# The final step of a graph network's last layer, moved from VectorE to ScalarE and GpSimd for three of four graphs

## The chip, the cores and the metric

One Trainium2 chip; the kernel runs on 8 of its cores, each with four of the 32 graphs, and the cores exchange nothing. The time is the device time of the slowest core in microseconds; lower is better.

## The reference

Four graph layers, each x = x + layer(relu(layernorm(x)), adj), on 32 graphs of 256 nodes with 256 features. Layer 0 weights the values by a softmax over nodes, layer 1 is attention with 8 heads, layer 2 a mean over neighbours, and layer 3, whose end the change touches, is

```
alpha = A * exp(leaky_relu(sj + si + ab))          # 256 x 256 for each graph
T = alpha / rowsum(alpha)
H = X W0 + T (X W1) + T T (X W2) + biases
x = x + relu(H)                                    # the final step
```

computed as `y1 = T(X W2) + X W1`, `H = T y1 + X W0 + bias`.

## The kernel before

A core's four graphs (0 to 3) run through the same steps, interleaved. A table `DUE` gives each step of each graph a place in one plan, sorted by these numbers; each engine walks through the plan and issues, in that order, the steps that are its own. `OWNER` says by a letter for each instance whether VectorE (V), ScalarE (S) or GpSimd (G) has a step. Each engine runs its queue in order, so a step that waits holds back all behind it. Waits are on semaphores that the step before increments. A 256x256 matrix lies in SBUF as two halves of 128 rows.

Products are made exact by splitting the operands in a high and a low part (`_hi`, `_lo`); TensorE first takes the passes on the high parts (`_mm`), then those on the low ones (`_ml`; for `hid` one for each output half, `hid_m0` and `hid_m1`).

The steps of layer 3 at the end of the plan, for a graph g:

- `xw2`, `xw1`, `xw0` (TensorE): X times the three weights. `xw0` and `xw1` are taken from PSUM by ScalarE (L586, L576); `xw0_bias` adds a row (VectorE's L599, two instructions).
- `e_bias` (VectorE, L868), `edge_mm` (TensorE), `e_relu` (ScalarE, L568) and `e_exp` (ScalarE, L573): the attention scores. `alpha` (two SBUF inputs; VectorE L876 or GpSimd L381) multiplies by the adjacency, `alpha_hi` and `alpha_lo` split it (VectorE L831, L879; GpSimd L381).
- `y1_mm`, `y1_ml` (TensorE), `a_inv` (VectorE, L886 and L887), `y1` (VectorE, L636), `y1_hi`, `y1_lo`.
- `hid_mm`, `hid_m0`, `hid_m1` (TensorE), and for each half `hid` (VectorE, L903): PSUM times 1/rowsum plus `v_rows`, to `spare`.
- `x_out` for each half (VectorE, L908): `x_even = max(spare, 0) + x_odd`, and `store` (SP, L363): 128 KB to memory.

A wait at the end of SP's queue holds the program until all eight stores have landed. Part 1 comes before part 0 in graphs 0 and 1. The last steps of ScalarE's queue, in order, are `e_exp` 2, `xt3_hi` 3, `xw1` 2, `xw0` 1, `xw2_hi` 3, `e_relu` 3, `e_exp` 3, `xw1` 3, `xw0` 2, `y1_hi` 3, `xw0` 3; of GpSimd's, `alpha` 2, `y1_lo` 1, `alpha_lo` 2, `y1_lo` 2.

Of the kernel before, what the change touches and what calls it, by code (L numbers as in the profile page):

```python
# [7 lines left out]
ALU = mybir.AluOpType  # L8
ACT = mybir.ActivationFunctionType
AX_XY = mybir.AxisListType.XY  # L10

P = 128
# [9 lines left out]

ROW_RING = 6
COL_RING = 8

# [58 lines left out]
    "store": (11581, 11448, 11994, 11960, 12790, 12823, 12936, 12970),  # L84
}

# [3 lines left out]
    "qk0": "SSSS", "x1_bias": "GGGG", "norm1": "SVSG", "q1": "SVVS", "k1": "VVVS", "v1": "VVVV",  # L91
    "pt": "SSVSSVSSVVVSVSSVSSVVSSSVVSVSVVSS", "s_wide": "GGGG", "r": "VSSV", "c_hi": "VVVS", "c_lo": "GGVV",
    "x2_bias": "GGGG", "norm2": "GVGS", "norm3": "GVGG", "alpha": "VVGV", "alpha_hi": "SSVV", "alpha_lo": "GGGV",
    "xw1": "SSSS", "y1_hi": "VVVS", "y1_lo": "VGGV", "xw0": "SSSS", "xw0_bias": "GVVV",
}

# [21 lines left out]

EACH = {"edge_dots": 3, "v0_hi": 2, "v0_lo": 2, "masked": HEADS, "neg": HEADS, "exp": HEADS, "heads_turn": HEADS, "pt": HEADS, "scores": 2, "context": 2,
        "hid": 2, "x_out": 2, "store": 2}
W_NAMES = ("q1", "k1", "v1", "o1", "n2", "h2", "h1", "h0")

# [36 lines left out]
def graph_layers_kernel(nc, x, adj, w_qk0, w_v0, w_q1, b_q1, w_k1, b_k1, w_v1, b_v1, w_o1, b_o1,  # L162
# [14 lines left out]
    with ExitStack() as ctx:  # L177
        def sb(name, shape, dt=F32):
            return ctx.enter_context(nc.sbuf_tensor(name, shape, dt))

        def sem(name):
            return ctx.enter_context(nc.semaphore(name))
# [4 lines left out]
        x_even = sb("x_even", [P, G, NT, D])  # L187
        x_odd = sb("x_odd", [P, G, NT, D])
        spare = sb("spare", [P, G, 2, NT, N])
# [6 lines left out]
        v_rows = sb("v_rows", [P, G, NT, D])  # L196
        heads = sb("heads", [P, ROW_RING + COL_RING, NT * N])
        p_rows, p_cols = heads[:, 0:ROW_RING, :], heads[:, ROW_RING:, :]
# [52 lines left out]
        s_stored = sem("s_stored")  # L251
# [8 lines left out]
        for _, name, g, part in PLAN:  # L260
            owner = OWNER[name][place(name, g, part)] if name in OWNER else ""
            if name.startswith("load") or name == "store":
                continue
            step = ONCE.get(name, name)
            for own, shared in SHARED.items():
                step = step.replace(own, shared)
            if (step, owner) not in signals:
                signals[step, owner] = [sem(f"s_{step}{owner}"), 0]
            signals[step, owner][1] += 1
            counts[name, g, part] = signals[step, owner][0], signals[step, owner][1]  # L270

        def done(step, g, part=0):
            return counts[step, g, part]
# [9 lines left out]
        def signal(step, g, part=0):  # L283
            return counts[step, g, part][0]
# [9 lines left out]
        def halves(step, g, width):  # L294
            at = FIRST_BANK[step][g]
            if step in WIDE:
                return work[:, at:at + 2, 0:width]
            return work[:, at, :].rearrange("p (t n) -> p t n", t=2)[:, :, 0:width]

        def whole(step, g, part=0):  # L300
            return work[:, FIRST_BANK[step][place(step, g, part) if step == "heads_turn" else g], :]
# [19 lines left out]
        def col_slot(g, h):  # L321
            return p_cols[:, (g * H + h) % COL_RING]

# [8 lines left out]
        @block.sync  # L332
        def _(sp):
            def row(ap):
                return ap.rearrange("(o n) -> o n", o=1)

            for _, step, g, h in PLAN:
                if step == "load_x" and g == 0:
                    sp.dma_start(x_even[:, 0, 0], x[0, 0:P, :]).then_inc(s_x[0], 16)
                    sp.dma_start(x_even[:, 0, 1], x[0, P:N, :]).then_inc(s_x_rest, 16)  # L340
                elif step == "load_x":
                    sp.dma_start(x_even[:, g], x[g].rearrange("(t p) d -> p t d", p=P)).then_inc(s_x[g], 16)
                if step == "load_adj":
                    sp.dma_start(adj_n[:, g], adj[g].rearrange("(t p) d -> p t d", p=P)).then_inc(s_adj[g], 16)
                if step == "load_wqk":
                    sp.dma_start(w_qk[:, :, :], w_qk0.rearrange("(k p) n -> p k n", p=P)).then_inc(s_wqk, 16)
                if step == "load_v0":
                    sp.dma_start(v0_in[:, g, :], w_v0[g * P:(g + 1) * P, :]).then_inc(s_v0[g], 16)
                if step == "load_w":
                    sp.dma_start(early[g], w_src[W_NAMES[g]].rearrange("(k p) n -> p k n", p=P)).then_inc(s_weights[g], 16)  # L350
                if step == "load_bqk":
                    for n, src in enumerate((b_q1, b_k1, b_v1)):
                        sp.dma_start(bias_in[KT * n:KT * (n + 1), :], src.rearrange("(k p) -> k p", p=P))\
                            .then_inc(s_bias_in, 16)
                if step == "load_rows":
                    for dst, src in ((bo_in[:, :], row(b_o1)), (b2_in[:, :], row(b2)), (bk_in[:, :], b_k3[:, :]),
                                     (a_in[:, :], a_w3.rearrange("n u -> u n")), (bv_in[:, :], row(b_v3)), (ab_in[:, :], row(a_b3))):
                        sp.dma_start(dst, src).then_inc(s_rows_in, 16)
                if step == "load_edge":
                    sp.dma_start(w_v[:, :, :], w_v3.rearrange("(k p) n -> p k n", p=P)).then_inc(s_edge_in, 16)  # L360
                if step == "store":
                    sp.wait_ge(*done("x_out", g, h))
                    sp.dma_start(out[g, h * P:(h + 1) * P, :], x_even[:, g, h]).then_inc(s_stored, 16)  # L363
            sp.wait_ge(s_stored, 16 * 2 * G)

        @block.gpsimd
        def _(pool):
# [6 lines left out]
            def add_row(dst, src, row, done_at):  # L374
                for r in range(NT):
                    last = nc.gpsimd.tensor_tensor(dst[:, r, :], src[:, r, :], row[:, :], ALU.add)
                last.then_inc(done_at, 1)

            def by_half(dst, a, b, op, done_at):
                for r in range(NT):  # L380
                    last = nc.gpsimd.tensor_tensor(dst[:, r, :], a[:, r, :], b[:, r, :], op)  # L381
                last.then_inc(done_at, 1)
# [3 lines left out]
            def then(ins):  # L386
                made[0] += 1
                ins.then_inc(s_pool_made, 1)
                pool.wait_ge(s_pool_made, made[0])

            for _, step, g, h in PLAN:
                if step in OWNER and owned(step, g, h) != "G":
                    continue
# [66 lines left out]
                if step == "y1_lo":  # L460
                    pool.wait_ge(*done("y1_hi", g))
                    by_half(left_hl[:, g, 1, :, 0:D], spare[:, g, 1], left_hl[:, g, 0, :, 0:D].bitcast(F32), ALU.subtract,
                            signal(step, g))
                if step == "xw0_bias":
                    pool.wait_ge(*done("tail_rows", 0))
                    pool.wait_ge(*done("xw0", g))
                    add_row(v_rows[:, g], v_rows[:, g], bk_row, signal(step, g))

        @block.scalar
        def _(act):  # L470
            for _, step, g, h in PLAN:
# [65 lines left out]
                if step == "pt":  # L537
                    at = g * H + h
                    act.wait_ge(*done("heads_turn", g, h))
                    if at >= COL_RING:  # L540
                        act.wait_ge(*done("context", (at - COL_RING) // H, (at - COL_RING) % H // STRIPS))
                    if 5 <= at < 8:
# [18 lines left out]
                if step == "xw2_hi":  # L561
                    act.wait_ge(*done("e_bias", g))
                    nc.scalar.activation(left_hl[:, g, 0, :, 0:D], halves("xw2_mm", g, D), ACT.Copy)\
                        .then_inc(signal(step, g), 1)
                if step == "e_relu":
                    act.wait_ge(*done("edge_mm", g))
                    for r in range(NT):
                        last = nc.scalar.activation(spare[:, g, 1, r], whole("edge_mm", g)[:, 0:N], ACT.Prelu,  # L568
                                                    bias=e_bias[:, g, r, 0:1], alpha=0.2)
                    last.then_inc(signal(step, g), 1)  # L570
# [18 lines left out]
        def _(dve):  # L589
# [59 lines left out]
            for _, step, g, h in PLAN:  # L649
# [151 lines left out]
                if step == "pt":  # L801
                    at = g * H + h
                    dve.wait_ge(*done("heads_turn", g, h))
                    if at >= COL_RING:
                        dve.wait_ge(*done("context", (at - COL_RING) // H, (at - COL_RING) % H // STRIPS))
                    if 5 <= at < 8:
# [336 lines left out]
```

## Time and profile before

| | |
|---|---|
| median of 3 runs | 142.3 us (141.91 to 142.7) |
| profiled execution | 141.58 us, span 139.8 us on core 5; the other cores 138.0 to 138.8 |
| busy | TensorE 94%, VectorE 86%, ScalarE 64%, GpSimd 54% of the span |
| VectorE, 126 to 130 us | 3.93 of 4.00 us busy |
| last VectorE work of the kernel | ends at 137.49 us |

The span runs from the first to the last instruction of a core; the time also holds what lies around it. An engine's busy share is an average; what a change is worth is read from the chain of waits, which goes back from the last instruction to what released each step.

### The profile page before, as it was taken

To read this page: it belongs to the slowest core of one execution; us is meant where nothing else is said; L and a number is where in the kernel's file an instruction comes from. 1 tells how busy PE (TensorE), PEld (TensorE's weight loads), DVE (VectorE), ACT (ScalarE), POOL (GpSimd) and SP (SyncE) were. 2 spreads that over 40 slices of the span, in tenths; PEclk is the share of its full clock that TensorE was granted. 3 is DMA by queue.
4 is the path that set the end of the run, shared out by engine and by line. 5 is a ranking of instruction groups with operands and counts; after the bars stand their busy time and mean duration, and the time that the engine had idled before them with its cause. 6 is when DMAs were issued, how large, how long until landed. Compare 5 with 4: busy or idle time off the path is not lost.

```text
span 139.8 us, 3419 instructions; the slowest of 8 cores (138.0 to 139.8 us)
## 1 busy us (share of the span) xinstructions
PE 130.9 (94%) x1129; PEld 117.2 (84%) x1129; DVE 120.5 (86%) x413; ACT 88.9 (64%) x247; POOL 75.3 (54%) x154
## 2 busy tenths in 40 slices
PE   5849899999999999999999999999999999999980
PEld 5849697699889878799589987789799999999980
DVE  2538789999999986989999899798898797989893
ACT  3403669844448895999699998587492771644420
POOL 2324997996974335252664455728338937951300
PEclk9977999999999999999999999999999999999998
DMA  4699970000000000000000000000000000022004
GB/s 107 166 256 294 312 257 7 0 0 0 2 7 0 0 7 0 0 5 0 0 5 0 2 2 5 0 0 5 0 0 0 0 5 2 0 75 80 0 0 150
DMA packets 6396, 6.12 MB, mean 44 GB/s; under 512 B 479, under 2 KB 6379, under 8 KB 6380
## 3 DMA queue, kind: packets, MB, share of 16 engines
q1 hardware_dynamic: 6380, 5.91, 14.4%
q8 instruction: 9, 0.15, 0.5%
q14 instruction: 7, 0.06, 0.1%
HBM read 4.86 MB, written 1.05 MB: 42 GB/s over the span
## 4 chain that ended last, share of the span: by engine, by line
PE 80%; DVE 5%; DMA 4%; POOL 3%; issue 2%; ACT 2%; SPq 2%; DVEq 0%
PE work L930 49%; PE work L916 13%; PE work L1043 5%; DMA adj_n<-in_adj 4%; PE work L1058 3%; PE work L1031 3%; DVE heads L797 2%; PE work L946 1%; POOL rstd L417 1%; PE work L1066 1%; ACT heads L534 1%; POOL spare L431 1%; PE work L984 1%; DVE heads L808 1%; PE work L995 1%
## 5 line engine op out<-in xcount | busy, mean ns | idle before, releaser
L534 ACT ACTIVATE heads<-heads,s_neg 128x256 f32<-128x256 f32 x64 | 31.7, 502 | 3.5 <-POOL s_neg L408 3.5
L797 DVE CUSTOM_DVE_ANT_0 heads<-work,adj_n 128x256 f32<-128x256 f32 x64 | 23.6, 417 | 1.7 <-PE work L1043 1.2
L930 PE MATMUL work<-w_h,xt_hl 128*128 128x256 f32 (+1 forms) x144 | 19.8, 284 | 0.0
L916 PE MATMUL work<-ident,heads 128*128 128x128 f32 x128 | 18.4, 275 | 0.5 <-ACT heads L534 0.5
L408 POOL TENSOR_SCALAR s_neg<-s_top 128x2 f32<-128x2 f32 x32 | 7.0, 222 | 21.0 <-DVE s_top L797 21.0
L930 PEld LDWEIGHTS work<-w_h,xt_hl 128*128 128x128 f32 x144 | 18.0, 189 | 0.1
L930 PE MATMUL work<-w_v,xt_hl 128*128 128x384 f32 (+1 forms) x96 | 17.4, 329 | 0.2 <-ACT xt_hl L498 0.2
L916 PEld LDWEIGHTS work<-ident,heads 128*128 128x128 f32 x128 | 14.2, 140 | 2.8 <-issue 1.7
L930 PEld LDWEIGHTS work<-w_v,xt_hl 128*128 128x128 f32 x96 | 15.0, 199 | 1.2 <-ACT adj_t L502 0.8
L930 PE MATMUL work<-left_hl,adj_hl 128*128 128x258 f32 (+1 forms) x96 | 13.3, 284 | 0.0
L544 ACT ACTIVATE heads<-work 128x512 f32<-128x512 f32 x18 | 10.2, 590 | 3.9 <-PE work L916 3.9
L417 POOL TENSOR_TENSOR rstd<-var_eps,half 128x2 f32<-128x2 f32 x16 | 12.0, 748 | 1.3
L534 ACT ACTIVATION_READ_ACCUMULATOR heads<-heads,s_neg 128x1 f32 x64 | 12.3, 193 | 0.0
L930 PEld LDWEIGHTS work<-left_hl,adj_hl 128*128 128x128 f32 x96 | 12.2, 189 | 0.0
L498 ACT ACTIVATE xt_hl<-work 128x512 fp32r<-128x512 f32 x12 | 7.2, 597 | 5.1 <-PE work L916 5.1
L416 POOL TENSOR_SCALAR var_eps<-moments 128x2 f32<-128x2 f32 x16 | 3.9, 245 | 10.9 <-DVE moments L708 10.1
L808 DVE COPY heads<-work 128x512 f32<-128x512 f32 x14 | 9.3, 684 | 0.4 <-PE work L916 0.4
L1043 PE MATMUL work<-k_cols,q_cols 32*128 32x256 f32 x128 | 9.2, 400 | 0.0
L703 DVE BATCH_NORM_STATS2 stats<-x_odd 128x6 f32<-128x256 f32 x24 | 8.9, 413 | 0.1
L724 DVE SCALAR_TENSOR_TENSOR xt_hl<-work,xt_hl 128x512 fp32r<-128x512 f32 x12 | 8.2, 681 | 0.1
L1058 PE MATMUL work<-heads,v_rows 128*32 128x256 f32 x128 | 8.2, 384 | 0.0
L381 POOL TENSOR_TENSOR left_hl<-spare,left_hl 128x256 fp32r<-128x256 f32 x8 | 5.5, 708 | 4.5 <-DVE left_hl L834 4.4
(151 smaller groups left out, 312.0 us busy)
## 6 DMA issues: line engine op xcount, KB each, us to landing
adj_n<-in_adj SPq DMA_DIRECT2D x4, 256.0 KB, 7.0
heads<-in_L_gnn_Wk SPq DMA_DIRECT2D x4, 256.0 KB, 6.1
out_x<-x_even SPq DMA_DIRECT2D x8, 128.0 KB, 1.8
x_even<-in_x SPq DMA_DIRECT2D x3, 256.0 KB, 6.4
x_even<-in_x SPq DMA_DIRECT2D x2, 128.0 KB, 2.1
heads<-in_L_gnn_W_v SPq DMA_DIRECT2D x2, 128.0 KB, 3.7
heads<-in_L_gnn_Wq SPq DMA_DIRECT2D x1, 256.0 KB, 6.5
heads<-in_L_gnn_Wv SPq DMA_DIRECT2D x1, 256.0 KB, 7.7
```

The source lines that it names most:

```text
L417: last = nc.gpsimd.tensor_tensor(rstd[:, g, n], var_eps[:, g, n], half[:, :], ALU.pow)
L498: nc.scalar.activation(flat(xt_hl[:, g, 0]), whole(f"turn{n}", g), ACT.Relu)\
L534: last = nc.scalar.activation(row_slot(g, h)[:, at], row_slot(g, h)[:, at], ACT.Exp, bias=s_neg[:, g, h, r:r + 1], accum_out=s_sum[:, g, r ...
L544: nc.scalar.activation(col_slot(g, h), whole("heads_turn", g, h), ACT.Copy).then_inc(signal(step, g, h), 1)
L703: last = nc.vector.bn_stats(stats[:, g, r], x_in(n, g)[:, r])
L724: nc.vector.scalar_tensor_tensor(out=flat(xt_hl[:, g, 1]), in0=whole(f"turn{n}", g), scalar=0.0, in1=flat(xt_hl[:, g, 0]).bitcast(F32), op ...
L797: last = nc.vector.tensor_tensor_reduce(row_slot(g, h)[:, r * N:(r + 1) * N], scores_ps(g, h)[:, r * N:(r + 1) * N], adj_n[:, g, r, :], SC ...
L808: nc.vector.tensor_copy(col_slot(g, h), whole("heads_turn", g, h)).then_inc(signal(step, g, h), 1)
L916: last = nc.tensor.transpose(dst[:, k * 256 + r * P:k * 256 + (r + 1) * P], src(r, k), ident[:, :])
L930: last = nc.tensor.matmul(dst[:, r], lhs(p, k, r), rhs(q, k, r), start=begins, stop=ends)
L1043: last = nc.tensor.matmul(scores_ps(g, h * STRIPS + i)[:, r * N:(r + 1) * N], q_cols[at, g % 2, h, r * P:(r + 1) * P], k_cols[at, g % 2, h ...
L1058: last = nc.tensor.matmul(halves("context", g, N)[i * HD:(i + 1) * HD, h], v_rows[:, g, k, head * HD:(head + 1) * HD], col_slot(g, head)[: ...
```

## The change

For graphs 0 to 2 the final step becomes two: `x_relu` on ScalarE, in place on `spare`, and `x_out` as a sum on GpSimd. Graph 3 stays as it was. The stores of graph 2 are issued by ScalarE, at the end of its queue; the others stay on SP. In ScalarE's queue `x_relu` stands behind `e_exp` 2 (graph 0, half 1), behind `xw1` 2 (graph 0, half 0), behind `e_relu` 3 (graph 1, both) and behind `xw0` 3 (graph 2, both). In GpSimd's, `x_out` stands ahead of `y1_lo` 1 (graph 0, half 1), behind it (graph 0, half 0), behind `alpha_lo` 2 (graph 1) and behind `y1_lo` 2 (graph 2).

```diff
+ACT_STORES = 2
...
-    "hid_m0": (11417, 11794, 12642, 12784), "x_out": (11576, 11443, 11989, 11955, 12785, 12818, 12931, 12965),
-    "store": (11581, 11448, 11994, 11960, 12790, 12823, 12936, 12970),
+    "hid_m0": (11417, 11794, 12642, 12784), "x_relu": (11528, 11385, 11905, 11866, 12756, 12796), "x_out": (11576, 11443, 11989, 11955, 12804, 12844, 12931, 12965),
+    "store": (11581, 11448, 11994, 11960, 12810, 12850, 12936, 12970),
...
-    "xw1": "SSSS", "y1_hi": "VVVS", "y1_lo": "VGGV", "xw0": "SSSS", "xw0_bias": "GVVV",
+    "xw1": "SSSS", "y1_hi": "VVVS", "y1_lo": "VGGV", "xw0": "SSSS", "xw0_bias": "GVVV", "x_out": "GGGGGGVV",
...
-        "hid": 2, "x_out": 2, "store": 2}
+        "hid": 2, "x_relu": 2, "x_out": 2, "store": 2}
...
-                if step == "store":
+                if step == "store" and g != ACT_STORES:
                     sp.wait_ge(*done("x_out", g, h))
                     sp.dma_start(out[g, h * P:(h + 1) * P, :], x_even[:, g, h]).then_inc(s_stored, 16)
...
+                if step == "x_out":
+                    pool.wait_ge(*done("x_relu", g, h))
+                    nc.gpsimd.tensor_tensor(x_even[:, g, h], spare[:, g, 0, h], x_odd[:, g, h], ALU.add)\
+                        .then_inc(signal(step, g, h), 1)
...
+                if step == "store" and g == ACT_STORES:
+                    act.wait_ge(*done("x_out", g, h))
+                    act.dma_start(out[g, h * P:(h + 1) * P, :], x_even[:, g, h]).then_inc(s_stored, 16)
+                if step == "x_relu":
+                    act.wait_ge(*done("hid", g, h))
+                    nc.scalar.activation(spare[:, g, 0, h], spare[:, g, 0, h], ACT.Relu).then_inc(signal(step, g, h), 1)
```

## Rows read from the trace of the kernel before

**Rows 1.** The chain of waits, core 5, 100 to 140 us: start, length, what.

```profile
125.89 9.95 PE work L930 x84
...
135.96 0.86 DVE spare L903 x2
136.82 0.33 DVE x_even L908
```

**Rows 2.** Timeline of VectorE: start us, length us, what, count.

```profile
120.41 0.48 DVE L903 SCALAR_TENSOR_TENSOR spare<-work,a_inv,v_rows 128x256 f32<-128x256 f32 x1
...
121.48 0.96 DVE L908 SCALAR_TENSOR_TENSOR x_even<-spare,x_odd 128x256 f32<-128x256 f32 x1
...
123.35 0.56 DVE L908 SCALAR_TENSOR_TENSOR x_even<-spare,x_odd 128x256 f32<-128x256 f32 x1
...
134.50 0.87 DVE L903 SCALAR_TENSOR_TENSOR spare<-work,a_inv,v_rows 128x256 f32<-128x256 f32 x2
135.29 0.74 DVE L908 SCALAR_TENSOR_TENSOR x_even<-spare,x_odd 128x256 f32<-128x256 f32 x2
...
136.75 0.74 DVE L908 SCALAR_TENSOR_TENSOR x_even<-spare,x_odd 128x256 f32<-128x256 f32 x2
```

**Rows 3.** Groups of ScalarE by form: count | busy us, mean ns | idle before.

```profile
L493 ACT ACTIVATE spare<-x_odd,mean_rstd,rstd 128x256 f32<-128x256 f32 x6 | 3.3, 594 | 3.7 <-POOL mean_rstd L420 3.7
...
L556 ACT ACTIVATE left_hl<-spare 128x512 fp32r<-128x512 f32 x4 | 2.5, 623 | 0.0
...
L482 ACT ACTIVATE w_v<-heads 128x256 fp32r<-128x256 f32 x2 | 0.8, 413 | 0.0
...
L550 ACT ACTIVATE left_hl<-spare 128x512 fp32r<-128x512 f32 x1 | 0.6, 632 | 0.0
```

**Rows 4.** Timeline of ScalarE around graph 3's scores.

```profile
121.49 0.60 ACT L498 ACTIVATE xt_hl<-work 128x512 fp32r<-128x512 f32 x1 [1.04 <-PE work L916]
...
125.92 0.84 ACT L568 ACTIVATE spare<-work,e_bias 128x256 f32<-128x256 f32 x2 [0.63 <-PE work L946]
126.80 0.63 ACT L573 ACTIVATE spare<-spare 128x512 f32<-128x512 f32 x1
```

**Rows 5.** A group of GpSimd by form.

```profile
L376 POOL TENSOR_TENSOR x_even<-x_odd,tail_rows 128x256 f32<-128x256 f32 x8 | 5.7, 733 | 2.3 <-DVE x_odd L842 2.3
```

**Rows 6.** Timeline of GpSimd, 122.12 to 122.2 us.

```profile
121.23 0.93 POOL L381 TENSOR_TENSOR spare<-spare,adj_t 128x256 f32<-128x256 f32 x1
122.12 0.92 POOL L381 TENSOR_TENSOR left_hl<-spare,left_hl 128x256 fp32r<-128x256 f32 x1
```

**Rows 7.** The instructions of line 903: duration ns min/median/max, first and last start.

```profile
L903 DVE SCALAR_TENSOR_TENSOR spare<-work,a_inv,v_rows x8: 470/474/484, 120.4 to 136.4; 128x256 f32<-128x256 f32 x8
```

**Rows 8.** Timeline of VectorE, 124 to 132 us.

```profile
124.51 0.15 DVE L868 TENSOR_TENSOR e_bias<-work,e_const 128x4 f32<-128x4 f32 x1
...
127.61 0.69 DVE L876 TENSOR_TENSOR spare<-spare,adj_t 128x512 f32<-128x512 f32 x1
128.33 0.43 DVE L831 CAST adj_hl<-spare 128x512 fp32r<-128x512 f32 x1
...
131.18 0.16 DVE L886 TENSOR_SCALAR a_inv<-work 128x2 f32<-128x2 f32 x1 [0.32 <-PE work L930]
...
131.64 0.88 DVE L636 SCALAR_TENSOR_TENSOR spare<-work,a_inv,rows 128x256 f32<-128x256 f32 x2
```

**Rows 9.** Timeline of TensorE's matmuls, 126 to 138 us.

```profile
126.67 1.60 PE L930 MATMUL work<-left_hl,adj_hl 128*128 128x258 f32 x12
...
129.53 1.61 PE L930 MATMUL work<-left_hl,adj_hl 128*128 128x258 f32 x12
...
132.80 3.03 PE L930 MATMUL work<-left_hl,adj_hl 128*128 128x256 f32 x24
```

**Rows 10.** The stores of line 363 after 135.6 us: issue ns, landing us.

```profile
L363 SPq DMA_DIRECT2D out_x<-x_even x4: 333/380/436, 135.7 to 137.6; - x4
...
DMA to landing us min/median/max: 1.7/2.0/2.2
```

## The prediction

> **What bounds the kernel now.** I read three kinds of view, in this order. The list of cores gives the profiled core 5 as the longest, 139.8 us; all cores run the same sequence, so I follow this one. Its chain of waits is TensorE nearly alone in the last 36 us. From 125.89 us it is one block of 84 matmuls in 9.95 us, 0.118 us each with no hole, and only from 135.84 is it VectorE: two `hid` steps of graph 3, then its two `x_out` [rows 1]. So before 135.84 an edit can cost time, by holding TensorE back, but can hardly gain any; behind it there are 1.65 us of VectorE and a store. The engines' own timelines give the times below. Last, GpSimd's timeline beside VectorE's shows what the two do to each other.
>
> Times are microseconds from the span's start. I write `hid` 2.0 for graph 2, half 0.
>
> **What is removed from VectorE.** Six `x_out`. A pair holds its queue for 0.67 us (135.29 to the next start at 135.96) [rows 1, 2]. Of graph 0 the first took 0.96 and the second 0.56, not 0.41 [rows 2]. In the tail, `hid` 3.0 started at 135.96 because of the pair of graph 2; its matmuls had ended about two matmuls before 135.84, near 135.6. Without the pair it starts at about 135.73, and `hid` 3.1 at 136.12. The end of `x_out` 3.1, now 136.75 + 0.74 = 137.49 [rows 2], would move to about 137.27: **-0.22 us**. That is all that can be gained, since the matmuls end when they end.
>
> **What ScalarE gets.** Six rectifiers of 128x256, SBUF to SBUF. The trace has none, but a 512-wide rectifier (L556) took 623 ns beside 632 for a plain copy (L550), so the function costs nothing extra, and the 256-wide copy took 413; the dearest 256-wide form, with scale and bias from memory, took 594 [rows 3]. I take 0.41, the row without such operands, with 0.32 from one start to the next, and keep 0.59 as the other end. ScalarE's queue is in order, so what stands behind each matters. Graph 0's first stands ahead of `xt3_hi` 3, which waits for TensorE until 121.49 [rows 4]; `hid` 0.1 ends at 120.89 [rows 2], so it is hidden. Its second delays `xw0` 1 by 0.3 us, which has until 125.6. Graph 1's pair stands between `e_relu` 3 (ends 126.76) and `e_exp` 3 (starts 126.80): both inputs are ready then, so `e_exp` 3 starts about **0.6 us later**, near 127.4, and ends near 128.0.
>
> **What GpSimd gets.** Six sums of 128x256; the same form took 0.733 us (L376) [rows 5]. It has room, but VectorE does not stay untouched. At 121.23 GpSimd's product ran until 122.16; VectorE's `x_out` 0.1, issued at 121.48, ended at 122.44, 0.28 behind it, and GpSimd's next one, issued at 122.12, took 0.92 [rows 2, 6]. The second `x_out` shows the same: 0.56, ending 0.28 after GpSimd. So of two instructions that both read two SBUF tiles, one stands until the other has ended, and they take turns. `hid`, which reads PSUM, is not touched: 470 to 484 ns in all eight [rows 7]. The Trainium skill, page "SBUF — State Buffer", section "Who interferes with whom", says this as a lock: a VectorE instruction with two SBUF inputs and a GpSimd one that reads SBUF exclude each other, and the second waits in full. By that rule the change trades 0.41 us of VectorE for 0.73 us in which VectorE's other sums stand, and the end comes at +0.5 rather than -0.2; the rows agree with 0.96 against 0.41.
>
> **Stretch 124 to 129.** GpSimd's `x_out` 0.0 falls near 124.2, where VectorE has the two sums of `xw0_bias` 1. Taking turns, `e_bias` 3 moves from 124.51 to about 125.3 [rows 8]; its reader `edge_mm` 3 is what TensorE does just ahead of the block of 125.89, so this just fits, and everything behind is 0.1 to 0.2 later. `alpha_hi` 2 and GpSimd's `alpha_lo` 2 come 0.85 later (end 127.3); the reader of the latter is the last third of the 12 matmuls that begin at 126.67, so from 127.6 [rows 9]. Then `x_out` 1.1 and 1.0 run on GpSimd from 127.28 to 128.70. `alpha` 3 on VectorE (two SBUF inputs), started at 127.61 before, now waits for `e_exp` 3 until 128.07 and then for GpSimd until 128.70. It ends at about 128.70 + 0.55 = 129.25 instead of 128.29, and `alpha_hi` 3 at 129.7 instead of 128.76 [rows 8]. `y1_mm` 3, its reader, begins at 129.53 [rows 9]: TensorE stands some **0.2 us**, for the first time in that block.
>
> **Stretch 129 to 137.** VectorE is 0.95 late at `alpha_hi` 3. Its idle time of 0.32 ahead of `a_inv` 3 and about a tenth behind it take up 0.4, so `y1` 3 starts at about 132.2 instead of 131.64 [rows 8]; from there to `hid` 2.0 its queue has hardly a hole, and that starts at about 135.05 instead of 134.50 [rows 2]: **+0.55**. Minus the removed 0.67, `hid` 3.0 starts at 135.84 and `hid` 3.1 ends at 136.7, so `x_out` 3 could end at 137.37.
>
> **The tail's lock.** `hid` 2.0 ends at 135.53; rectifier to 135.98; hand-over 0.1 (from TensorE to VectorE it was 0.12 [rows 1]); GpSimd's sum 136.07 to 136.80. VectorE's `x_out` 3.0, issued at 136.63, stands until 136.80 and ends at 137.08. GpSimd's second sum, issued at 136.76, ends 0.60 after that (as 123.04 after 122.44 above), at 137.68. `x_out` 3.1 waits for it and ends at 137.96. Against 137.49: **+0.47**.
>
> **The stores.** Before, each store landed 1.7 to 2.2 us after issue [rows 10]; the last was issued at about 137.56 and landed at 139.4. ScalarE's two would be issued near 136.9 and 137.8, with nothing queued behind them; SP's last near 138.0. With 2.1 and 1.8 both last ones land near 139.9: again +0.5. SP loses the two stores that stood ahead of graph 3's, but it was free when these came. No row shows a store issued by ScalarE; I take SP's figures, with nothing and the 0.44 us of a slow issue as bounds. The Trainium skill, page "DMA: Bandwidth & Descriptors", section "Issuing engines are not separate DMA queues", says that a second issuer saves only the issuing time; by that, moving these two gains nothing here.
>
> **Sum.** -0.67 (pair removed) + 0.55 (late `y1` 3) + 0.59 (turns with GpSimd in the tail) = **+0.47**, about +0.5 us. The profiled execution took 141.58 for its span of 139.8, so 142.1 for such a one; the median of the runs shown is 142.3 (141.91 to 142.7), 0.7 above it. On the median: **142.8 us**, 0.35% slower. A measurement of this kernel can tell about 0.5% (0.7 us) from no change, so this counts as no change.
>
> **Rivals.**
> A. *The lock costs nothing* (GpSimd's sums miss VectorE's, or the halves fall between). For it: in a few tenths either order is possible. Against: GpSimd's pair of graph 2 can't be done before `x_out` 3.0 is issued. Then `e_exp` 3 alone is late, by 0.6; `alpha` 3 ends at 128.75, TensorE isn't held, `y1` 3 is 0.1 late and `x_out` 3.1 ends at 137.27 to 137.4: 142.1 to 142.2.
> B. *TensorE is held at `y1_mm` 3* (slower side). If `alpha_hi` 3 ends after 130.0 instead of 129.7, TensorE stands 0.5 or more, and all that follows with it. With rectifiers of 0.59, `e_exp` 3 is 1.0 late, `alpha_hi` 3 ends at 129.9 and each hand-over in the tail is 0.18 longer: `x_out` 3.1 ends near 138.34, +0.85, 143.15. For it: the three waits (ScalarE's queue, the lock, VectorE's queue) stand in one line. Against: the plain copies took 0.41.
> C. *ScalarE's last store lands last.* Its issue at 137.8 leaves no slack against SP's at 138.0. Each tenth above 2.1 us from issue to landing counts; with 0.44 more the end is at +0.9, 143.2. No row speaks for or against.
> D. *All is hidden*: the delays up to `y1` 3 vanish in idle time and the lock takes what the removed pair gave; 142.3.
>
> **Chances.** Forecast 0.45, A 0.17, B 0.16, C 0.10, D 0.12. Range 141.8 to 143.3: from A less the scatter of the runs (0.4) to B and C. Faster by over 0.5% (below 141.6) needs A and scatter: 0.05. B, C and the upper part of the forecast pass 143.0: 0.30. Within 0.5%: 0.65.
>
> **What the profile after should show.** L908 on VectorE twice in place of eight times, one of the two well above 0.41 us; ScalarE's new rectifiers near 0.41 and `e_exp` 3 0.6 later behind `e_relu` 3; `alpha` 3 of 0.9 to 1.2 us instead of 0.69; a hole of about 0.2 on TensorE ahead of `y1_mm` 3; GpSimd's sums of 0.73 to 0.92; two stores on ScalarE's queue, and the last landing some 4 us after TensorE's end, against 3.6 now. The prediction is wrong if GpSimd's sums leave VectorE alone (then A), if TensorE has more holes after 118 than that one (then B or worse), or if a store from ScalarE takes clearly over 2.2 us.

## The result, and the profile after

The changed kernel is slower: 142.82 us against 141.94 (medians of 20 runs each), ratio 1.0058, 95% interval 1.0031 to 1.0085, so +0.8 us with 0.4 to 1.2. The ratio leaves out disturbed runs, in which the cores of one die were over 1% longer at a lower clock or the run was over 1.5% above the fastest of its kernel (4 of the changed kernel's 20).

Forecast were 142.8 and +0.5 on 142.3. That 142.8 was met almost exactly is luck: the three runs that it started from gave 142.3 where twenty gave 141.94, and the medians lie 0.9 apart and not 0.5. "No change within 0.5%", which had a chance of 0.65, was missed narrowly if the ratio is taken as it is, though its interval holds 1.005. The experiments below put the part of the change itself at about 0.5 us.

The chain of waits of the changed kernel (core 5, span 141.7 us) is again TensorE until the end, but it now has two breaks, one just ahead of the block of [rows 1] and one inside it.

```profile
122.43 0.44 PE work L927 x4
122.87 4.04 PE work L941 x34
126.91 0.02 issue
126.93 0.40 PE work L957 x2
127.33 3.78 PE work L941 x32
131.12 0.07 issue
131.19 6.15 PE work L941 x50
...
137.44 0.18 DVE spare L914
137.62 0.22 issue
137.84 0.47 DVE spare L914
138.31 0.76 DVE x_even L919
```

To compare executions, I take a mark that no edit touches: the start of the last four transposes of graph 3 (`turn3` 3, the row of 122.43, whose first record starts at 122.27; before, at 120.86). So this trace runs 1.41 us behind the one before, and 1.41 is taken off below. From the mark I measure **A** to TensorE's end, **B** to the end of VectorE's last `x_out`, **C** to the end of the span. Medians over the eight cores:

| | A | B | C |
|---|---|---|---|
| before | 14.92 | 16.55 | 18.92 |
| changed | 15.29 | 17.12 | 19.50 |
| difference | +0.37 | +0.57 | +0.58 |

In these two traces the eight cores agree within 0.13 us in A and in B. C spreads more, from 18.79 to 19.08 before and from 19.39 to 20.33 after. TensorE itself gives +0.37, what follows it +0.20, and the stores nothing in the median.

VectorE's timeline shows the waits that lead to the two breaks; it answers to [rows 8].

```profile
125.10 1.61 DVE L610 TENSOR_TENSOR v_rows<-v_rows,tail_rows 128x256 f32<-128x256 f32 x2 [0.81 <-ACT v_rows L597]
126.64 0.15 DVE L879 TENSOR_TENSOR e_bias<-work,e_const 128x4 f32<-128x4 f32 x1
...
129.38 1.20 DVE L887 TENSOR_TENSOR spare<-spare,adj_t 128x512 f32<-128x512 f32 x1 [0.88 <-ACT spare L584]
130.61 0.43 DVE L842 CAST adj_hl<-spare 128x512 fp32r<-128x512 f32 x1
...
133.51 0.88 DVE L647 SCALAR_TENSOR_TENSOR spare<-work,a_inv,rows 128x256 f32<-128x256 f32 x2
...
136.38 0.87 DVE L914 SCALAR_TENSOR_TENSOR spare<-work,a_inv,v_rows 128x256 f32<-128x256 f32 x2
137.44 0.88 DVE L914 SCALAR_TENSOR_TENSOR spare<-work,a_inv,v_rows 128x256 f32<-128x256 f32 x2 [0.19 <-PE work L941]
138.23 1.18 DVE L919 SCALAR_TENSOR_TENSOR x_even<-spare,x_odd 128x256 f32<-128x256 f32 x2
```

The two sums of `xw0_bias` 1 took 1.61 us together and not 0.75; `e_bias` 3 is 0.72 late, and `edge_mm` 3 behind it is the first break. `alpha` 3 waited 0.88 for `e_exp` 3 and then took 1.20 itself; `alpha_hi` 3 ended 0.87 late, which is the second break.

ScalarE's and GpSimd's timelines beside it:

```profile
127.37 0.84 ACT L579 ACTIVATE spare<-work,e_bias 128x256 f32<-128x256 f32 x2
128.10 0.72 ACT L575 ACTIVATE spare<-spare 128x256 f32<-128x256 f32 x2
128.72 0.63 ACT L584 ACTIVATE spare<-spare 128x512 f32<-128x512 f32 x1
```

```profile
124.92 0.63 POOL L382 TENSOR_TENSOR left_hl<-spare,left_hl 128x256 fp32r<-128x256 f32 x1
125.51 0.92 POOL L467 TENSOR_TENSOR x_even<-spare,x_odd 128x256 f32<-128x256 f32 x1
...
128.59 1.44 POOL L467 TENSOR_TENSOR x_even<-spare,x_odd 128x256 f32<-128x256 f32 x2
...
137.38 1.41 POOL L467 TENSOR_TENSOR x_even<-spare,x_odd 128x256 f32<-128x256 f32 x2 [2.83 <-ACT spare L575]
```

`xw0_bias` 1 stood twice: for the second half of `y1_lo` 1 (124.92 to 125.55), which GpSimd's sum for graph 0, half 1, had pushed back, and then for the sum for half 0 (125.51 to 126.43). Its first sum ended 0.28 behind the one, its second 0.28 behind the other.

The rectifier pair took 0.72, with 0.62 from its start to that of `e_exp`. GpSimd's two sums ran from 128.59 to 130.03, and `alpha` 3, issued at 129.38, ended at 130.58: 0.55 behind the second of them.

### The profile page after: what moved, and what is told of

The parts are those of the page before. It is cut to its first block, busy times and chain, and to the rows that moved or that the text cites. A ratio compares the mean times of both kernels' runs of the same rounds, so it can differ in the third digit from the quotient of the medians.

```text
span 141.7 us, 3425 instructions; the slowest of 8 cores (138.6 to 141.7 us)
## 1 busy us (share of the span) xinstructions
PE 132.1 (93%) x1129; PEld 118.1 (83%) x1129; DVE 119.8 (85%) x407; ACT 90.9 (64%) x253; POOL 79.8 (56%) x160
## 4 chain that ended last, share of the span: by engine, by line
PE 80%; DVE 5%; DMA 4%; POOL 3%; issue 2%; SPq 2%; ACT 1%; DVEq 0%
PE work L941 49%; PE work L927 13%; PE work L1054 5%; DMA adj_n<-in_adj 4%; PE work L1069 3%; PE work L1042 3%; DVE heads L808 2%; PE work L957 2%; POOL rstd L418 1%; PE work L1077 1%; ACT heads L539 1%; POOL spare L432 1%; PE work L995 1%; DVE heads L819 1%; PE work L1006 1%
## 5 line engine op out<-in xcount | busy, mean ns | idle before, releaser
L941 PE MATMUL work<-w_v,xt_hl 128*128 128x384 f32 (+1 forms) x96 | 18.3, 340 | 0.2 <-ACT xt_hl L503 0.2
L941 PEld LDWEIGHTS work<-w_v,xt_hl 128*128 128x128 f32 x96 | 15.7, 206 | 1.2 <-ACT adj_t L507 0.8
L941 PE MATMUL work<-xt_hl,w_k 128*128 128x256 f32 x48 | 7.4, 293 | 0.0
```

Source lines behind the costliest of these rows:

```text
L941: last = nc.tensor.matmul(dst[:, r], lhs(p, k, r), rhs(q, k, r), start=begins, stop=ends)
```

## The experiments

The runs came in four batches, each with its own runs of the kernel before. The ratio of two kernels also carries the granted clock of the executions, which differs from one to the next; the busy times by stretch show where it is lost (core 5 of the changed kernel, 14 us each; the number behind POOL's is the granted clock, a mean over the stretch, with 1.00 for 2.4 GHz; before, it had 0.88, 1.00 and 1.00):

```profile
0.00:14.00 14.00, 9.55 (x44) 9.32 (x45) 7.16 (x31) 3.51 (x6) 3.63 (x13) 0.80 0.72 195
14.00:28.00 14.00, 13.66 (x80) 11.30 (x80) 11.20 (x43) 10.29 (x24) 12.24 (x19) 0.95 0.50 154
28.00:42.00 14.00, 13.95 (x108) 12.11 (x107) 13.82 (x46) 6.70 (x20) 11.85 (x18) 1.00 0.01 2
```

From 42 us to TensorE's end it is 1.00 on every core in all fourteen traces, so A and B, which start far behind, don't depend on it. For the timed runs I also fitted, for each kernel and the kernel before in its batch, the span of every core of every run in the ratio against its clock, with one slope for both (105 to 140 us for a clock of 1.0), and give the difference that is left. Its interval counts the cores as independent and is therefore too narrow: the same kernel gave -0.14 and 0.00 in two batches. A, B, C are medians over the eight cores of the profiled execution.

| kernel | ratio, 95% | span at equal clock | A | B | C |
|---|---|---|---|---|---|
| before | | | 14.92 | 16.55 | 18.92 |
| changed, again | 1.0059 (1.0026 to 1.0092) | +0.51 ± 0.13 | 15.31 | 17.11 | 19.48 |
| all stores on SP | 1.0055 (1.0017 to 1.0093) | +0.65 ± 0.12 | 15.27 | 17.11 | 19.69 |
| graphs 0, 1 only | 1.0075 (1.0042 to 1.0108) | +0.33 ± 0.13 | 15.29 | 17.07 | 19.37 |
| graph 2 only | 1.0031 (0.9993 to 1.0069) | +0.17 ± 0.13 | 14.92 | 16.59 | 18.91 |
| rectifiers behind `e_exp` 3 | 1.0043 (1.0013 to 1.0073) | +0.23 ± 0.14 | 14.97 | 16.84 | 19.51 |
| graph 1's sums later | 1.0028 (0.9996 to 1.0061) | +0.27 ± 0.14 | 14.96 | 16.90 | 19.70 |
| unused rectifiers alone | 1.0007 (0.9963 to 1.0052) | -0.12 ± 0.14 | 14.92 | 16.58 | 18.87 |
| graph 1's rectifiers twice | one run, not compared | | 15.59 | 17.43 | 20.42 |
| one half moved | 1.0015 (0.9983 to 1.0047) | +0.11 ± 0.12 | 14.94 | 16.35 | 18.86 |
| two halves moved | 0.9946 (0.9913 to 0.9978) | -0.14 ± 0.12 | 14.78 | 16.20 | 18.74 |
| the same, again | 0.9967 (0.9940 to 0.9994) | 0.00 ± 0.13 | 14.78 | 16.20 | 18.70 |
| two halves, store 2.1 on ScalarE | 0.9995 (0.9960 to 1.0030) | -0.15 ± 0.13 | 14.78 | 16.20 | 18.56 |

**The changed kernel again.** No edit.

> The changed kernel once more, as the yardstick of this batch. I measure three stretches on each core, all from the start of the last four 128x128 transposes of graph 3 (turn3 3): A to TensorE's end, B to the end of the last x_out on VectorE, C to the end of the span. Before: A 14.87 to 14.97, B 16.5 to 16.6, C 18.8 to 19.1. Changed: A 15.21 to 15.34, B 17.07 to 17.14, C 19.4 to 19.9 with one core at 20.3. Theory (waits on TensorE and turns with GpSimd): these come again, A 15.3, B 17.1, and the ratio of times is 1.003 to 1.008. Rival (the measured difference is the granted clock of the single executions): A and B may come again but the ratio falls to within 1.000 to 1.003.

A and B came again within 0.02, in another execution; the ratio too, 1.0059. At equal clock +0.51 is left. In this batch the mean granted clock was 0.9941 against 0.9962 before; 0.0021 at a slope of 105 is 0.2 us of mean span, which goes a good part of the way from 0.5 to 0.8. Whether the change itself lowers the clock stays open: in the batch of the rectifiers behind `e_exp` 3 the kernel before had 0.9949.

**Which graphs cost.** Graphs 0 and 1 alone:

```diff
-    "x_out": "GGGGGGVV"
+    "x_out": "GGGGVVVV", "x_relu": "SSSSNN"      # N: left out
-ACT_STORES = 2
+ACT_STORES = -1
```

> Graphs 0 and 1 moved as in the change, graph 2's final step and stores as before. Theory: the two holes on TensorE stay, so A is 15.3 as in the changed kernel; behind TensorE's end the pair of graph 2 is back on VectorE but no GpSimd sum stands in the way, so B minus A is 1.65 to 1.7 as before, B 16.95, C 19.3: +0.35 us on before, ratio 1.002 to 1.003. Rival (the tail does it): A is 14.9 and the ratio 1.000.

A was 15.29, as the theory said. B was 17.07, 0.12 above it: B minus A did not fall back to 1.65, it was 1.78. The chain of waits of this kernel (core 0) shows why:

```profile
122.62 0.41 ACT spare L575
123.03 0.50 ACT v_rows L597
...
134.24 0.27 DVE v_rows L610
134.51 0.06 issue
134.58 0.18 DVE v_rows L610
134.75 0.16 issue
134.91 0.87 DVE spare L914 x2
135.78 0.16 DVE x_even L919
...
136.37 0.87 DVE spare L914 x2
137.23 0.33 DVE x_even L919
```

In the tail the chain lies on VectorE's queue and not on TensorE: VectorE brings its delay from `alpha` 3 to the end. Followed back, the chain starts with ScalarE's rectifier of graph 0, half 0, and `xw0` 1 behind it: `xw0_bias` 1 waited for that one. How the first break splits between this rectifier and GpSimd's instructions, no run shows. The ratio, 1.0075, was higher than expected; its clocks were the lowest of the batch (0.9932), and at equal clock +0.33 is left. Graph 2 alone:

```diff
-    "x_out": "GGGGGGVV"
+    "x_out": "VVVVGGVV", "x_relu": "NNNNSS"
```

> Only graph 2's final step moved, with its stores on ScalarE; graphs 0 and 1 as before. Theory: no hole on TensorE, A 14.9 as before; hid 3.0 starts 0.2 earlier than before, and x_out 3.0 then stands for GpSimd's second sum; B 16.4 to 16.8, so within 0.2 of before, ratio 0.999 to 1.001. Rival (the tail alone costs what was measured, 0.8 us): B 17.1 or more with A at 14.9.

A 14.92 and B 16.59: nothing gained, nothing lost. The timed ratio, 1.0031, was above the expected 0.999 to 1.001, with an interval that holds 1; at equal clock it was +0.17. So in B graphs 0 and 1 cost 0.52 and graph 2 costs 0.04 to 0.05, alone or on top of them. On core 0 `hid` 3.0 waits for TensorE here, as hoped, and then `x_out` 3 takes 1.04 us for two where it was 0.74:

```profile
136.36 0.88 DVE L914 SCALAR_TENSOR_TENSOR spare<-work,a_inv,v_rows 128x256 f32<-128x256 f32 x2 [0.33 <-PE work L941]
137.15 1.04 DVE L919 SCALAR_TENSOR_TENSOR x_even<-spare,x_odd 128x256 f32<-128x256 f32 x2
```

**The break ahead of `y1_mm` 3.** Three kernels take its causes apart. The rectifiers moved behind `e_exp` 3:

```diff
-    "x_relu": (11528, 11385, 11905, 11866, 12756, 12796)
+    "x_relu": (11528, 11385, 11950, 11949, 12756, 12796)
```

> Graph 1's two rectifiers stand behind e_exp 3 in ScalarE's queue instead of ahead of it. A: from the start of turn3 3 to TensorE's end (before 14.9, changed 15.3); B: to the end of the last x_out on VectorE (16.6 and 17.1). Theory (the hole ahead of y1_mm 3 comes from e_exp 3 being 0.45 late plus the wait of alpha 3 for GpSimd's sums): e_exp 3 follows e_relu 3 at once, alpha 3 starts 0.6 earlier and is out before or while GpSimd's first sum starts; at most one wait of 0.3 to 0.7 is left for alpha_hi or alpha 3, so the hole ahead of y1_mm 3 falls from 0.25 to 0 to 0.1 and A is 15.05 to 15.2 (the hole ahead of edge_mm 3 stays). Rival (only GpSimd's sums matter, whatever ScalarE does): the hole stays 0.25 and A 15.3.

GpSimd's sums of graph 1 held back:

```diff
-    "x_out": (11576, 11443, 11989, 11955, ...
+    "x_out": (11576, 11443, 12161, 12160, ...
...
                     pool.wait_ge(*done("x_relu", g, h))
+                    if g == 1:
+                        pool.wait_ge(*done("alpha_lo", 3))
```

(with the two stores moved behind them in the plan).

> GpSimd's two sums of graph 1 wait until alpha_lo 3 is done; ScalarE's rectifiers stay ahead of e_exp 3. Theory: alpha 3 is late by the 0.45 of e_exp 3 alone and takes 0.69 instead of 1.2, so alpha_hi 3 is out some 0.5 earlier than in the changed kernel, before TensorE wants it: no hole ahead of y1_mm 3, A 15.05 (the hole of edge_mm 3 stays). Rival (the wait is ScalarE's, the long record of alpha 3 is not the lock): A 15.3 and alpha 3 still 1.2 us.

Only ScalarE's part, with no sum on GpSimd at all (graph 1's rectifiers write to the unused `spare[:, 1, 1, h]`; `x_out` and stores as before):

```diff
-    "x_out": "GGGGGGVV"
+    "x_out": "VVVVVVVV", "x_relu": "NNSSNN"
-                    nc.scalar.activation(spare[:, g, 0, h], spare[:, g, 0, h], ACT.Relu)...
+                    nc.scalar.activation(spare[:, g, 1, h], spare[:, g, 0, h], ACT.Relu)...
```

> All x_out on VectorE and all stores on SP as before; ScalarE makes graph 1's two rectifiers in the change's place, into a buffer that nobody reads. So e_exp 3 alone is late. Theory: e_exp 3 ends 0.45 to 0.6 later, alpha 3 waits for it 0.0 to 0.1 only since VectorE is busy with x_out 1 until then, plus what is left of the 0.4: alpha_hi 3 at most 0.4 later, TensorE not held: A 14.9, ratio 1.000. Rival (ScalarE's part alone opens the hole): A 15.05 or more.

In each of the three the break was gone: the gap ahead of `y1_mm` 3, 0.24 us above the usual pitch in the changed kernel, was 0.00. `alpha` 3 and `alpha_hi` 3 on core 0, first with the rectifiers behind, then with the sums later:

```profile
124.98 0.69 DVE L887 TENSOR_TENSOR spare<-spare,adj_t 128x512 f32<-128x512 f32 x1 [0.40 <-ACT spare L584]
125.71 0.84 DVE L842 CAST adj_hl<-spare 128x512 fp32r<-128x512 f32 x1
```

```profile
126.14 0.69 DVE L889 TENSOR_TENSOR spare<-spare,adj_t 128x512 f32<-128x512 f32 x1 [0.87 <-ACT spare L586]
126.86 0.43 DVE L844 CAST adj_hl<-spare 128x512 fp32r<-128x512 f32 x1
```

In the first, `alpha` 3 slips in ahead of GpSimd's sums and `alpha_hi` 3 waits instead, 0.84 for 0.43, although it is a cast with one SBUF input; in the second the idle time for `e_exp` 3 is 0.87, as in the changed kernel (0.88), and `alpha` 3 takes 0.69 instead of 1.20. So the 0.5 us of extra duration is GpSimd's sum, and the break needs both: ScalarE's delay alone (unused rectifiers) and GpSimd's sums without it are each covered by TensorE's lead. Both A values came out below what I had written (14.97 and 14.96 for 15.05 to 15.2 and 15.05); I had left out that the change also closes a gap, see the next section. The unused rectifiers alone left A, B and C within 0.05 of where they were before.

The last one doubles the suspected cost:

```diff
+                    if g == 1:
+                        nc.scalar.activation(spare[:, 1, 1, h], spare[:, 1, 0, h], ACT.Relu)
                     nc.scalar.activation(spare[:, g, 0, h], spare[:, g, 0, h], ACT.Relu)...
```

> The changed kernel with each of graph 1's rectifiers made twice (the first of each into a buffer that nobody reads), so e_exp 3 is 0.62 later still. Theory (the three waits stand in one line and TensorE has no slack left there): the hole ahead of y1_mm 3 grows by the 0.62 less what alpha 3 no longer waits for GpSimd (0.5), then the second sum: between 0.1 and 0.6, A 15.4 to 15.9. Rival (slack left): A 15.3.

A 15.59: the break grew from 0.24 to 0.55 us, half of the 0.62 that was added; the chain of waits of core 0 runs through ScalarE there.

```profile
127.13 0.31 ACT spare L576
127.44 0.31 ACT spare L577
127.74 0.53 ACT spare L586
128.27 0.02 issue
128.29 0.91 DVE spare L889
129.20 0.02 issue
129.22 0.44 DVE adj_hl L844
129.66 0.14 issue
129.80 6.15 PE work L943 x50
```

**The stores.**

```diff
-ACT_STORES = 2
+ACT_STORES = -1
```

> All eight stores issued by SP, nothing else changed. Theory (issuer does not matter, landing is 1.8 to 2.1 us from either): A 15.3, B 17.1, C within 0.1 of the changed kernel's 19.4 to 19.6; SP issues graph 2's stores before graph 3's are ready, so no store waits for another; ratio like the changed kernel's. Rival (ScalarE's two stores cost time, in their landing or ahead of the span): C is 0.2 or more shorter and the time 0.2 to 0.5 us lower than with ScalarE's stores.

My theory fell here in C: it was 19.69, 0.2 above the changed kernel's 19.48 and not within 0.1. A and B did not move. The timed runs don't tell the two apart (1.0055 against 1.0059; at equal clock +0.65 against +0.51). The last store was issued 0.26 us after the last `x_out`, against 0.07 before and in the changed kernel (medians over the cores). On core 0 `x_out` 3.1 ends at 136.49, and SP's timeline there (two windows; the middle store is in both) has three stores one behind another:

```profile
135.90 0.81 SPq L364 DMA_DIRECT2D out_x<-x_even  x2
...
136.27 0.92 SPq L364 DMA_DIRECT2D out_x<-x_even  x2
```

From 135.90 to 137.19 SP does nothing but issue, 0.33 to 0.45 us for each store, and the last one starts late. With ScalarE's two stores SP is free for graph 3's; what they save is issuing time.

**Could a part of it be kept?** One half of graph 2 moved, so that GpSimd's sum is over before `x_out` 3.0 comes; and with it `x_out` 0.1, the one that had stood 0.96 us ahead of `xt3_lo` 3 [rows 2]:

```diff
-    "x_out": "GGGGGGVV"
+    "x_out": "VVVVVGVV", "x_relu": "NNNNNS"      # one half
+    "x_out": "VGVVVGVV", "x_relu": "NSNNNS"      # two halves
-ACT_STORES = 2
+ACT_STORES = -1
```

(graph 2's `x_out` and `store` at their old places in the plan).

> The kernel before with one single half moved: x_out 2.1 as ScalarE's rectifier and GpSimd's sum; everything else, all stores too, as before. A: from the start of turn3 3 to TensorE's end (before 14.92), B: to the end of the last x_out on VectorE (16.55), C: to the span's end (18.9). Theory: hid 3.0 can start as soon as its matmuls are out, 0.2 earlier; GpSimd's one sum (about 0.85 to 1.6 us after hid 2.1 starts) is over before or just as x_out 3.0 is issued: A 14.9, B 16.3 to 16.4, C 18.7: a gain of 0.2, ratio 0.997 to 1.000. Rival (the sum still stands in x_out 3.0's way): B 16.6 or more.

> As the one-half kernel, and x_out 0.1 moved too: it stood 0.96 us on VectorE ahead of xt3_lo 3, for which TensorE waited about 0.1. Theory: that hole closes; x_out 0.0 stays on VectorE and GpSimd has no sum beside xw0_bias 1 but y1_lo 1's, so e_bias 3 is 0 to 0.3 late and edge_mm 3 is not held: A 14.8 to 14.85, B 16.2 to 16.3, C 18.6: a gain of 0.3, ratio 0.996 to 0.999. Rival (y1_lo 1, pushed behind the sum, holds VectorE's xw0_bias 1 and so edge_mm 3): A 14.95 to 15.1.

A and B were as expected in both: B was 16.35 and 16.20, a gain of 0.20 and 0.35 at VectorE's end. C gained only 0.06 and 0.18 where 0.2 and 0.3 were expected, and the reason is SP again: last issue 0.22 and 0.26 us after `x_out` 3.1. The timed runs of the one half show no gain (1.0015, outside the expected 0.997 to 1.000). In the two-halves kernel `e_bias` 3 is 0.3 late and `edge_mm` 3 isn't held. So the third kernel gave store 2.1 to ScalarE:

```diff
-                if step == "store" and g != ACT_STORES:
+                if step == "store" and (g, h) != ACT_STORES:
...
+ACT_STORES = (2, 1)
```

> The kernel with the two halves 0.1 and 2.1 moved, and store 2.1 issued by ScalarE instead of SP. A: start of turn3 3 to TensorE's end; B: to the end of the last x_out on VectorE; C: to the span's end; L: from the end of the last x_out to the issue of the last store. With all stores on SP: A 14.78, B 16.20, C 18.74, L about 0.25, since three stores of 0.33 to 0.45 us stand in SP's queue one behind another; before: L 0.07. Theory (SP's queue is what lies between B and C): L falls back to 0.07, C to 18.5 to 18.6: against before -0.35 to -0.4 us, ratio 0.995 to 0.998. Rival (issuing is hidden, the landing sets C): C stays 18.7.

> The kernel with the two halves moved and all stores on SP, once more and on the same chip as the one above. A 14.78, B 16.20, C 18.7; ratio 0.995 to 0.999 if the first measurement (0.9946) was the kernel, 0.998 to 1.002 if it was the clock.

The issue came 0.07 us after `x_out` again and C was 18.56: 0.36 below before in the profile, as expected. The timed runs do not settle it. The two halves with SP's stores gave 0.9946 and 0.9967, both intervals below 1; with ScalarE's store the ratio was 0.9995, with an interval up to 1.003, and the expected 0.995 to 0.998 was missed. At equal clock all three lie between -0.15 and 0. The profile shows 0.18 to 0.36 us less in C; the timed runs show at most 0.15 at equal clock, and a ranking among the three is below what they can tell.

## Why the prediction was right, and where it was not

Step by step, times less 1.41:

| step | forecast | measured |
|---|---|---|
| rectifier, 128x256 | 0.41 | 0.407 to 0.420 |
| `e_bias` 3 starts | 125.3 | 125.23 |
| `e_exp` 3 starts | 127.4 | 127.31 |
| `alpha` 3 ends | 129.25 | 129.17 |
| `alpha_hi` 3 ends | 129.7 | 129.63 |
| TensorE's break ahead of `y1_mm` 3 | 0.2 | 0.24 |
| `y1` 3 starts | 132.2 | 132.10 |
| `hid` 2.0 starts | 135.05 | 134.97 |
| `hid` 3.0 starts | 135.84 | 136.03 |
| `x_out` 3.1 ends | 137.96 | 137.99 |

Up to `hid` 2.0 every time holds within 0.1 us, since each wait was read from a row of the same kind: the turns of [rows 2] and [rows 6], the idle times of [rows 8], the copy of [rows 3]. The sum, +0.47, came out as +0.57 in B and +0.51 in the timed runs at equal clock. Three steps were off, and that the sum still fits is in part luck.

*"So this just fits"* for `edge_mm` 3. There was a break of 0.20 us on TensorE (median), but mostly because TensorE came there 0.15 earlier: against the mark `edge_mm` 3 itself is only 0.05 late. The change also took `x_out` 0.1 from ahead of `xt3_lo` 3, for which TensorE had waited about 0.15: the 34 matmuls after the transposes took 4.04 us, and in the chain of the kernel before 4.21:

```profile
121.46 4.21 PE work L930 x34
```

"It can hardly gain any" was right in size but hid this gap; the two-halves kernel keeps it closed and has A at 14.78. Net, TensorE ends 0.37 late (medians over the cores): -0.15 for the closed gap, +0.20 and +0.24 for the breaks, and +0.08 in the first matmul after the second one. For `xw0` 1 the prediction had slack "until 125.6"; there was none, as `xw0_bias` 1 idled 0.81 us until it came.

*"Minus the removed 0.67, `hid` 3.0 starts at 135.84"* and *"0.59 (turns with GpSimd in the tail)"*. The prediction had TensorE stand for 0.2 us and then left this out of the start of `hid` 3.0: its own 135.73 plus 0.2 is later than 135.84. With TensorE 0.37 late, `hid` 3.0 waited for TensorE (0.19 idle in the row of 137.44) and not for its queue. GpSimd's second sum, started at 138.07, was ahead of `x_out` 3.0, issued at 138.23, so VectorE stood once and not twice: `x_out` 3.0 took 0.84 instead of 0.41, `x_out` 3.1 0.41. Behind TensorE's end the tail on core 5 is +0.18: -0.25 (`hid` 3 no longer late behind TensorE) + 0.43 (one wait); +0.20 in the medians. The two errors cancel: the sum had too little for TensorE and too much for the lock (0.59, where 0.43 was waited). The right terms are +0.37 and +0.20. For the same reason the last store landed 3.8 us behind TensorE's end (median), and not the 4 of the prediction.

*"Moving these two gains nothing here"*. The stores on ScalarE were worth 0.2 us in C. SP was free in the kernel before, when a pair of stores came each 1.45 us; in the changed kernel four come within 1.4 us, and SP alone was late by 0.19. The Trainium skill's sentence (page "DMA: Bandwidth & Descriptors", section "Issuing engines are not separate DMA queues") that a second issuer saves only the time to issue is borne out: 0.26 against 0.07 us. What I drew from it was wrong, because I priced the issue in the old order.

Of the rivals, A is excluded by the duration of `alpha` 3 (1.20, and 0.69 when the sums wait); D by A and B, which repeat; C, since SP's last store was the last to land on every core (ScalarE's took 1.7 to 2.1 us, and once 2.5 on core 2, where SP's beside it took 2.5 too). B's sign, more holes on TensorE than one, did show, but the one ahead of `edge_mm` 3 cost 0.05 net, and `alpha_hi` 3 ended at 129.63, not after 130.0: B is the forecast's own mechanism and went 0.17 further on TensorE than the 0.2. The Trainium skill, page "SBUF — State Buffer", section "Who interferes with whom", states the lock that three of these terms rest on; the trace agrees, with 0.5 us on `alpha` 3, 0.86 on the two sums of `xw0_bias` 1 and 0.43 on `x_out` 3.0.

The single timed comparison reads +0.8, outside the forecast's own 0.5% bound by a little. The repeated one at equal clock gives +0.5. In the repeated runs the clock accounts for 0.2 us of the rest; for the first comparison the clocks of the kernel before are not on record, so its rest stays open between the clock and the landing of the last stores.

## What to carry to other kernels

Relieving a busy engine is worth only what the chain of waits shows on it: here six instructions left VectorE's queue, and its last work ended 0.57 us later. Look too at what the step pushes back in GpSimd's own queue, as `y1_lo` 1 here. And what goes to an in-order queue belongs behind the step that TensorE is going to want. Two halves, chosen so that GpSimd's sum stands in nobody's way, brought that end 0.35 us forward where six had put it back.

## What the runs showed that I had not expected

The landing of the last store varies from core to core. It took 1.81 to 2.06 us from its issue before, and 1.82 to 2.77 in the changed kernel, where the slow ones were cores 2 and 3 together; with graph 1's sums later it took 2.1 to 2.7 on six cores and 1.9 to 2.0 on the other two. That the last four stores come closer together (within 1.33 us, and 1.83 before) does not explain it: with graph 2 alone they come just as close, and the last took 1.83 to 1.87 on all eight cores. Since the time is that of the slowest core, this may add some tenths in single executions; no run isolates it.
